# The last stage of an eight-core decoder kernel with another common order of its items

## The chip, the cores and the metric

The kernel runs on the 8 cores of one Trainium2 chip. Each core takes 2 of the 16 batch rows, called batch 0 and batch 1 below, and no core waits for another. The metric is the time on the device, in microseconds (us), of the slowest core. PE is TensorE, DVE is VectorE, ACT is ScalarE, POOL is GpSimd, SP is the queue that issues DMAs.

## The reference, cut to what matters

The input x is 16 x 256 x 128. Two layers follow one another, each with three sublayers; every sublayer reads a layer norm of x and adds its result to x. The stage that is changed computes the end of layer 0 (the feed-forward part, for batch 1 only) and all of layer 1 for batch 1, and for batch 0 the attention and what follows it.

```python
x = x + _L0_attn_ref(_layernorm(x), ...)            # Toeplitz mixing
x = x + _L0_xattn_ref(_layernorm(x), ctx_1024, ...) # 1601 keys
x = x + _L0_ffn_ref(_layernorm(x), ...)             # fp4-quantised linears: silu(gate) * up, then down
x = x + _L1_attn_ref(_layernorm(x), ...)            # h = lam * h + (1 - lam) * x_b, then a linear
x = x + _L1_xattn_ref(ctx_1024, ctx_1024, _layernorm(x), ...)
x = x + _L1_ffn_ref(_layernorm(x), ...)             # three linears, tanh

def _L1_xattn_ref(k, v, q, Wk, Wv, Wq, Wo):         # 16 heads of 8, causal, 256 queries and keys
    scores = jnp.where(causal, qp @ kp.T, -jnp.inf)
    out = softmax(scores, axis=-1) @ vp
    return out @ Wo.T
```

## The kernel before, in words

Three stages follow one another, each with its own instruction block per engine: `stage_first`, `stage_cross` (the attention over 1601 keys, with the first half of batch 0's later work in its gaps) and `stage_late`. `late_order()` returns one list of 144 items, and all five engines of `stage_late` walk the same list: each issues its share of an item and then goes on to its share of the next one that concerns it. So the list sets the order of work on every engine, and an engine that waits holds up everything that stands behind on it, whether or not that depends on the wait.

An item is a kind and a key. The key is (batch, ...). The kinds that matter, in the order of the data, with the line of the kernel before at which the engines work:

- `XTOK`, `XNORM`, `XAPPLY`, `XQUANT` 0 to 9: batch 1's tokens are transposed, normalised and quantised (DVE). `XQT` turns them back. `GATE` and `UP` are two products each (PE L1469); ACT takes an exponential and a copy of each gate, `SIGMOID` is a logarithm and an exponential on ACT and a product on DVE (L1694); DVE multiplies at `UP` (L1690). `HQUANT` 0 to 9 quantises the hidden layer (DVE from L559 to L576), `HQT` and `DOWN` finish the sublayer (DVE adds at L1697).
- `MEAN`, `VARIANCE`: a layer norm (0 before the recurrence, 1 before the attention, 2 before the last sublayer). `RIN`, `ROUT`: the recurrence. `QNATC`: the queries (ACT L1627); DVE splits them into bf16 parts (L1729 to L1737, the q split below). `QSTACKA`, `QSTACKB`: eight transposes each on PE (L1422) and one copy each, A by ACT (L1623) and B by DVE (L1723).
- The causal attention runs in four groups of four heads, key (batch, group, j). `CMAX`: PE writes a mask (L1430) and the scores (L1440), DVE takes the maximum of each row, negated (L1743), into the tile c_nmax; j = 0 and 1 are 256 wide, j = 2 and 3 are 512 wide, and PE makes them in pairs. After j = 3 POOL splits the maxima into three parts (L1800 to L1806). `CSHIFT`: PE transposes the queries with these parts (L1422), ACT copies them (L1631, tile Qs). `CEXP`: PE makes mask and scores again, transposed, and ACT exponentiates (L1639), also in pairs. `CVALUE`: eight products with the values (PE L1549, L1551); ACT copies the result for batch 0 (L1641), DVE for batch 1 (L1746). `CDEN`: one product (PE L1555), a logarithm and an exponential on ACT (L1645, L1647), and the normalisation, by POOL for batch 0 (L1789), by DVE for batch 1 (L1749). `COUT`: four products, one for each group, each waiting for its group's normalisation (PE L1559), and DVE's sum onto x (L1697).
- `FINAL` (three linears in one product; DVE scales at L1755), `TOKENS` (x turned; DVE copies at L1760), `TANH` and the store.

Except for `CVALUE`, every item that PE makes takes the next of five PSUM banks in turn, in the order of the list, so an item waits until the item five places ahead of it has been read out of its bank:

```python
i = where[kind, k] - len(ring)
if i >= 0:

    last = users[i]
    pe.wait_ge(late.freed[last[0]], late.at[last])
```

A dictionary `WAITS` puts dummy products on PE ahead of certain items (tile lwarm); it goes by items, not by places, and stays as it is. In the trace the memory of the tile Kst carries several tiles of the attention, so ACT's and DVE's writes to Kst at L1639 to L1649 and L1746 to L1760 are the exponentials, values, denominators and last results.

Of the kernel before, what the change touches and what calls it, by code (L numbers as in the profile page):

```python
# [22 lines left out]
B = ROWS // NCORES  # L23
# [599 lines left out]
RECUR, CAUSAL, FINISH = range(3)  # L623
# [18 lines left out]
def token_items(n):  # L642
    return [("XTOK", n), ("XNORM", n), ("XAPPLY", n)] + [("XQUANT", (n, k)) for k in range(QSTEPS)]


def gate_items(n):
    return [("XQT", n)] + [(kind, (n, k)) for kind in ("GATE", "UP", "SIGMOID") for k in range(TPC)]


def hidden_items(n):  # L650
    return [("HQUANT", (n, k)) for k in range(QSTEPS)]


def down_items(n):
    return [("HQT", (n, j)) for j in range(NSL)] + [("DOWN", n)]


def norm_items(n, use):
    return [("MEAN", (n, use)), ("VARIANCE", (n, use))]


def recurrence_items(n):
    return norm_items(n, RECUR) + [("RIN", n), ("ROUT", n)]


def query_items(n):
    return norm_items(n, CAUSAL) + [("QNATC", n), ("QSTACKA", n), ("QSTACKB", n)]


def causal_items(n):  # L670

    out = []
    for q in range(-2, QGROUPS + 2):
        if 0 <= q + 2 < QGROUPS:
            out += [("CMAX", (n, q + 2, j)) for j in range(4)]
        if 0 <= q < QGROUPS:
            out += [("CSHIFT", (n, q))] + [("CEXP", (n, q, j)) for j in range(4)]
        if 0 <= q - 1 < QGROUPS:
            out.append(("CVALUE", (n, q - 1)))
        if 0 <= q - 2 < QGROUPS:  # L680
            out.append(("CDEN", (n, q - 2)))
    return out + [("COUT", n)]


def last_items(n):
    return [("FINAL", n), ("TOKENS", n)]


def woven(*lists):

    spread = [((i + 0.5) / len(items), k, i) for k, items in enumerate(lists) for i in range(len(items))]
    return [lists[k][i] for _, k, i in sorted(spread)]
# [542 lines left out]


def late_order():


    tops = lambda q: [("CMAX", (0, q, j)) for j in range(4)]  # L1240
    exps = lambda q: [[("CSHIFT", (0, q))]] + [[("CEXP", (0, q, j)), ("CEXP", (0, q, j + 1))] for j in (0, 2)]
    one = lambda items: [[x] for x in items]
    flat = lambda lists: [x for items in lists for x in items]
    tokens, hidden, gates, down = token_items(1), hidden_items(1), gate_items(1), down_items(1)
    causal = causal_items(1)
    out = tokens[0:1] + [("CVAL", 1)] + tops(0) + tokens[1:3]
    out += flat(woven(one(tokens[3:]), exps(0))) + tops(1)[0:2]
    out += gates[0:5] + tops(1)[2:] + tops(2)[0:2] + gates[5:] + tops(2)[2:] + [("CVALUE", (0, 0))]
    out += flat(woven(one(hidden[0:8]), exps(1) + exps(2))) + hidden[8:]
    centre, variance, r_in, r_out = recurrence_items(1)  # L1250
    out += down[0:3] + tops(3)[0:2] + down[3:] + [centre] + tops(3)[2:] + [variance, r_in, ("CVALUE", (0, 1)), ("CDEN", (0, 0)), r_out]
    out += exps(3)[0]
    centre, variance, natural, *stacks = query_items(1)
    out += [centre, ("CVALUE", (0, 2)), variance, natural, ("CDEN", (0, 1))] + exps(3)[1] + exps(3)[2]
    out += stacks + [("CVALUE", (0, 3)), ("CDEN", (0, 2)), ("CDEN", (0, 3))]
    out += causal[0:8] + [("COUT", 0)] + causal[8:17] + norm_items(0, FINISH)[0:1] + causal[17:24] + norm_items(0, FINISH)[1:]
    out += last_items(0) + causal[24:]
    return out + norm_items(1, FINISH) + last_items(1) + [("TANH", n) for n in range(B)]


class Late:
# [621 lines left out]
def program(nc, a, out):  # L1883
    g = Shared()
    with ExitStack() as ctx:
# [12 lines left out]
        with nc.Block() as block:  # L1898
            @block.vector
            def _(dve):  # L1900
                for n, v in enumerate((LN_EPS, 1e-18, 1e-8, 1.0, LN_EPS ** 2, HD * LN_EPS)):
                    nc.vector.memset(g.eps[:, n:n + 1], v)

        order = late_order()
        all_items = late_in_cross() + order
        weights, quantizer = FfnWeights(nc, g, a, ctx), Quantizer(nc, g, ctx)
# [59 lines left out]
```

## Time and profile before

| | us |
|---|---|
| median of 3 runs | 346.82 (346.45 to 348.58) |
| the profiled execution's own time | 346.25 |
| its span, first to last instruction of the slowest core (core 2) | 344.3 |
| around the span | 1.95 |
| last stage on core 2, from PE's first item to the end of the span | 266.1 to 344.3 |

The profile shows one execution, on the slowest of its cores. Times are counted from the start of core 2's span. A row of the timeline gives the start, the duration, the engine, the line, the operation, what it writes and reads, how many instructions are merged in it, and in brackets how long the engine had been idle before it and which instruction ended that. The last stage begins at another moment on each core.

### The profile page before, as it was taken

To read this page: it belongs to the slowest core of one execution; us is meant where nothing else is said; L and a number is where in the kernel's file an instruction comes from. 1 tells how busy PE (TensorE), PEld (TensorE's weight loads), DVE (VectorE), ACT (ScalarE), POOL (GpSimd) and SP (SyncE) were. 2 spreads that over 40 slices of the span, in tenths; PEclk is the share of its full clock that TensorE was granted. 3 is DMA by queue.
4 is the path that set the end of the run, shared out by engine and by line. 5 is a ranking of instruction groups with operands and counts; after the bars stand their busy time and mean duration, and the time that the engine had idled before them with its cause. 6 is when DMAs were issued, how large, how long until landed. Compare 5 with 4: busy or idle time off the path is not lost. (4 is left out here: it accounts for less than half of the span.)

```text
span 343.9 us, 8998 instructions; the slowest of 8 cores (340.3 to 344.3 us)
## 1 busy us (share of the span) xinstructions
PE 295.7 (86%) x3049; PEld 140.7 (41%) x3049; DVE 226.6 (66%) x455; ACT 214.0 (62%) x354; POOL 79.5 (23%) x149
## 2 busy tenths in 40 slices
PE   7586998789889988999998899987997888888873
PEld 3245676536532333323334233323535344444442
DVE  0385964659788787788876997896224876346322
ACT  1165436555367868878795787978774455473653
POOL 5046319148101021010112252233000120214100
PEclk9988999899999999999999999999999999999997
DMA  7999322220322220000000000000000000000001
GB/s 130 300 310 294 122 72 107 102 106 37 97 76 104 103 103 5 0 3 2 0 2 3 2 4 0 2 3 0 3 2 0 3 2 1 2 0 4 2 0 31
DMA packets 6668, 18.39 MB, mean 53 GB/s; under 512 B 912, under 2 KB 2912, under 8 KB 6624
## 3 DMA queue, kind: packets, MB, share of 16 engines
q1 hardware_dynamic: 6128, 17.65, 15.9%
q8 instruction: 26, 0.43, 0.5%
q10 hardware_dynamic: 496, 0.16, 0.2%
q14 instruction: 18, 0.15, 0.1%
HBM read 15.91 MB, written 1.90 MB: 52 GB/s over the span
## 5 line engine op out<-in xcount | busy, mean ns | idle before, releaser
L1131 DVE TENSOR_REDUCE mpart<-banks 128x2 f32<-128x802 f32 x128 | 122.3, 990 | 23.3 <-PE banks L921 22.3
L1087 ACT ACTIVATE pT<-banks 128x1024 f32<-128x1024 f32 (+1 forms) x104 | 105.8, 1023 | 32.7 <-PE banks L934 31.9
L949 PE MATMUL acc<-pT,v 128*9 128x256 f32 (+1 forms) x832 | 64.4, 381 | 0.4 <-ACT accS L1081 0.2
L921 PE MATMUL banks<-Kst,Qu 64*128 64x401 f16 x256 | 42.1, 335 | 6.8 <-DVE mpart L1131 2.9
L934 PE MATMUL banks<-Qs,Kst 64*128 64x256 bf16 (+1 forms) x416 | 41.0, 274 | 4.0 <-ACT pT L1087 2.0
L934 PEld LDWEIGHTS banks<-Qs,Kst 64*128 64x128 f16 (+1 forms) x416 | 13.0, 95 | 49.4 <-issue 49.4
L921 PEld LDWEIGHTS banks<-Kst,Qu 64*128 64x128 bf16 x256 | 14.0, 93 | 30.0 <-issue 26.8
L949 PEld LDWEIGHTS acc<-pT,v 128*9 128x9 f32 (+1 forms) x832 | 12.4, 88 | 22.0 <-issue 21.4
L1743 DVE TENSOR_REDUCE c_nmax<-lring 128x2 f32<-128x256 f32 (+1 forms) x32 | 15.7, 549 | 7.5 <-PE lring L1440 7.3
L310 PE MATMUL pv<-wvc,xcols 128*128 128x256 f32 x64 | 17.9, 419 | 0.7 <-DVE vs L486 0.7
L486 DVE SCALAR_TENSOR_TENSOR vs<-pv,tscale,bvb 128x256 f32<-128x256 f32 x32 | 13.8, 476 | 6.1 <-PE pv L310 5.9
L1184 POOL TENSOR_TENSOR accS<-accS,rinv 128x256 f32<-128x256 f32 x7 | 5.1, 727 | 51.8 <-ACT rinv L1071 51.8
L425 ACT ACTIVATE vs<-vs 128x1024 f32<-128x1024 f32 x8 | 8.5, 1057 | 13.4 <-DVE vs L486 13.4
L1639 ACT ACTIVATE Kst<-lring 128x256 f32<-128x256 f32 (+1 forms) x32 | 13.7, 488 | 4.7 <-PE lring L1440 4.7
L450 DVE BATCH_NORM_STATS2 st<-xnat 128x6 f32<-128x128 f32 x36 | 7.3, 277 | 12.9 <-DMA xnat<-in_x_rows_dram 12.9
L167 POOL TENSOR_TENSOR kn<-kU,krs 128x512 f32<-128x512 f32 (+1 forms) x8 | 8.2, 1028 | 30.4 <-ACT krs L157 27.3
L310 PEld LDWEIGHTS pv<-wvc,xcols 128*128 128x128 f32 x64 | 12.4, 207 | 3.6 <-issue 1.9
L1430 PE MATMUL lring<-l_masks,identb 128*128 128x256 bf16 x64 | 12.2, 272 | 1.7 <-DVE c_nmax L1743 1.0
L1163 POOL TENSOR_TENSOR Qn<-emax,ezero 128x8 bf16<-128x8 f32 x8 | 1.8, 229 | 48.5 <-DVE emax L1136 48.5
L291 PE MATMUL pv<-identb 128*128 128x512 bf16 x34 | 10.2, 454 | 2.0 <-DVE identb L445 2.0
L1631 ACT COPY Qs<-lring 128x512 bf16<-128x512 bf16 x8 | 4.7, 584 | 11.2 <-PE lring L1422 11.2
L907 PE MATMUL acc<-identb 128*128 128x256 bf16 x69 | 11.3, 276 | 0.0
(337 smaller groups left out, 463.1 us busy)
## 6 DMA issues: line engine op xcount, KB each, us to landing
Kst<-kscr SPq DMA_DIRECT2D x32, 200.1 KB
xnat<-in_x_rows_dram SPq DMA_DIRECT2D x4, 512.0 KB, 12.4
xcols<-in_x_cols_dram SPq DMA_DIRECT2D x4, 512.0 KB, 15.3
ctxT<-in_ctx_cols_dram SPq DMA_DIRECT2D x2, 800.5 KB, 11.7
kscr<-khl SPq DMA_DIRECT2D x4, 400.2 KB
wt<-in_weights_dram SPq DMA_DIRECT2D x1, 576.0 KB, 18.4
cm<-in_const_mats_dram SPq DMA_DIRECT2D x1, 512.0 KB, 15.5
wt<-in_weights_dram SPq DMA_DIRECT2D x1, 320.0 KB, 3.7
```

The lines of the kernel that those rows point to most:

```text
L291: nc.tensor.matmul(pv[:, 0, :, :].rearrange("p k d -> p (k d)"), g.identb[:, :], g.identb[:, :].unsqueeze(1).broadcast_to([P, 4, P]), star ...
L310: ins = nc.tensor.matmul(pv[:, m % 2, k, :], xcols[:, 2 * m + k, :], wvc[:, :], start=True, stop=True)
L486: ins = v.scalar_tensor_tensor(out=vs[:, m // 2 % VSB, t % 4, :], in0=pv[:, m % 2, k, :], scalar=scale[:, t:t + 1], in1=bvb[:, :], op0=ALU ...
L907: mm(out, g.identb[:, :], g.identb[:, :].unsqueeze(1).broadcast_to([P, 2, P]), start=True, stop=True, skip_group_check=True)
L921: ins = mm(out[:, o, 0:UCOL], Qu[b][64 * o:64 * o + 64, 2 * q + i, P * half:P * half + P], keys.Kst[b][64 * o:64 * o + 64, 2 * q + i, 400 ...
L934: ins = mm(out[0:r, o, L * i:L * i + L], keys.Kst[b][64 * o:64 * o + 64, 2 * q + i, P * kt:P * kt + r], Qs[b][64 * o:64 * o + 64, 2 * q + ...
L949: ins = mm(acc[32 * i:32 * i + HD + 1, 0:L], keys.v9[b][0:r, kt, 4 * q + i, :], pT[s % PBUF][0:r, i % 2, L * (i // 2):L * (i // 2) + L], s ...
L1087: activation(pT[s % PBUF][0:r, :, :], two_banks("SCORES", s)[0:r, :, :], ACT.Exp).then_inc(exp_done, 1)
L1131: v.tensor_reduce(mpart[gr % 2][:, half, 2 * i:2 * i + 2, c], two_banks("PAIR", n)[:, :, 0:UCOL], AX.X, ALU.max)\
L1430: mm(part, identb, self.masks[:, mask, :].unsqueeze(1).broadcast_to([P, 2, P]), start=True, stop=False, skip_group_check=True)
L1639: activation(dst, src[:, 0:w], ACT.Exp).then_inc(self.exped, 1)
L1743: v.tensor_reduce(dst, src[:, 0:w].rearrange("p (i k) -> p i k", i=2), AX.X, ALU.max, negate=True).then_inc(self.maxed, 1)
```

## The change

`late_order()` now returns a list of the same 144 items, written out, in another order. No item, instruction of an item, buffer or wait rule is changed; what an item waits for in its bank follows from its new place. The lines of everything behind the function are smaller by 20. In the order of the list:

- Batch 0's first pair of maxima stands ahead of `XTOK`. `GATE (1, 1)`, `UP (1, 0)` and `UP (1, 1)` stand behind and between batch 0's maxima of groups 1 and 2, and both `SIGMOID` directly ahead of `HQUANT`. `CSHIFT (0, 2)` stands next to `CSHIFT (0, 1)`, and the exponentials of both groups are spread otherwise over `HQUANT`. `DOWN` stands ahead of `CMAX (0, 3, 0)`.
- `CDEN (0, 0)` stands behind `ROUT` and `CSHIFT (0, 3)`. `CDEN (0, 1)` and `CDEN (0, 2)` stand behind batch 0's last exponentials and ahead of `QSTACKA`; `CVALUE (0, 3)` stands between `QSTACKA` and `QSTACKB`; `CDEN (0, 3)` stands behind batch 1's first pair of maxima.
- `COUT 0` stands behind `CMAX (1, 1, 1)` instead of `CMAX (1, 1, 3)`. `CSHIFT (1, 0)` and batch 0's `MEAN` and `VARIANCE` stand ahead of or among batch 1's maxima of group 2, whose exponentials of group 0 follow them; the second pair of group 3's maxima stands behind `FINAL 0`, `TOKENS 0` and `CEXP (1, 1, 3)`.
- Batch 1's last denominators: `CSHIFT (1, 3)` ahead of `CVALUE (1, 1)`, `CDEN (1, 1)` ahead of `CVALUE (1, 2)`.

```diff
 def late_order():
-
-
-    tops = lambda q: [("CMAX", (0, q, j)) for j in range(4)]
...
-    out += stacks + [("CVALUE", (0, 3)), ("CDEN", (0, 2)), ("CDEN", (0, 3))]
-    out += causal[0:8] + [("COUT", 0)] + causal[8:17] + norm_items(0, FINISH)[0:1] + causal[17:24] + norm_items(0, FINISH)[1:]
-    out += last_items(0) + causal[24:]
-    return out + norm_items(1, FINISH) + last_items(1) + [("TANH", n) for n in range(B)]
+    return [('CMAX', (0, 0, 0)), ('CMAX', (0, 0, 1)), ('XTOK', 1), ('CVAL', 1), ('XNORM', 1), ('CMAX', (0, 0, 2)),
...
```

DVE at batch 1's gates, between the token quantisation and the hidden quantisation (c_nmax is batch 0's maxima, q_t the gate, l_h the hidden layer). Before:

```order
L1743 TENSOR_REDUCE c_nmax<-lring 128x2 x2
L1690 TENSOR_TENSOR q_t<-lring,q_t 128x352 x2
L1743 TENSOR_REDUCE c_nmax<-lring 128x2 x4
L1694 TENSOR_TENSOR l_h<-q_t,l_h 128x352 x2
L1743 TENSOR_REDUCE c_nmax<-lring 128x2 x2
L559 TENSOR_REDUCE q_top<-l_h 128x22 x2
```

After:

```order
L1723 TENSOR_REDUCE c_nmax<-lring 128x2 x6
L1670 TENSOR_TENSOR q_t<-lring,q_t 128x352
L1723 TENSOR_REDUCE c_nmax<-lring 128x2 x2
L1670 TENSOR_TENSOR q_t<-lring,q_t 128x352
L1674 TENSOR_TENSOR l_h<-q_t,l_h 128x352 x2
L559 TENSOR_REDUCE q_top<-l_h 128x22 x2
```

Four of batch 0's maxima now stand ahead of the first product with the gates, and the hidden quantisation follows directly on the products with the sigmoids.

ACT between batch 1's queries (L1627 before, L1607 after) and its stack copy (L1623, L1603); the rows with 128x256 and 128x512 "x2" are batch 0's last exponentials, the pairs L1645, L1647 (L1625, L1627) are denominators. Before:

```order
L1627 ACTIVATE Kst<-lring,l_tok_rs 128x128 x2
L1645 ACTIVATE Kst<-lring 128x256
L1647 ACTIVATE Kst<-Kst 128x256
L1639 ACTIVATE Kst<-lring 128x256 x2
L1639 ACTIVATE Kst<-lring 128x512 x2
L1623 COPY Qu<-lring 128x1024
L1641 COPY Kst<-lacc 128x256
L1645 ACTIVATE Kst<-lring 128x256
L1647 ACTIVATE Kst<-Kst 128x256
```

After:

```order
L1607 ACTIVATE Kst<-lring,l_tok_rs 128x128 x2
L1619 ACTIVATE Kst<-lring 128x256 x2
L1619 ACTIVATE Kst<-lring 128x512 x2
L1625 ACTIVATE Kst<-lring 128x256
L1627 ACTIVATE Kst<-Kst 128x256
L1625 ACTIVATE Kst<-lring 128x256
L1627 ACTIVATE Kst<-Kst 128x256
L1603 COPY Qu<-lring 128x1024
L1621 COPY Kst<-lacc 128x256
```

Two denominators instead of one stand ahead of the stack copy, and behind the exponentials.

DVE from its stack copy (L1723 before, L1703 after) to the sum behind batch 1's output product (the last row). Before:

```order
L1723 COPY Qu<-lring 128x1024
L1743 TENSOR_REDUCE c_nmax<-lring 128x2 x8
L1697 TENSOR_TENSOR xT<-lring,xT 128x256
L1743 TENSOR_REDUCE c_nmax<-lring 128x2 x8
L1755 SCALAR_TENSOR_TENSOR Kst<-lring,l_tok_rs,wp 128x128 x2
L1760 COPY Kst<-lring 128x256
L1746 COPY Kst<-lacc 128x256 x2
L1749 TENSOR_TENSOR Kst<-Kst 128x256
L1746 COPY Kst<-lacc 128x256
L1749 TENSOR_TENSOR Kst<-Kst 128x256
L1746 COPY Kst<-lacc 128x256
L1749 TENSOR_TENSOR Kst<-Kst 128x256 x2
```

After:

```order
L1703 COPY Qu<-lring 128x1024
L1723 TENSOR_REDUCE c_nmax<-lring 128x2 x6
L1677 TENSOR_TENSOR xT<-lring,xT 128x256
L1723 TENSOR_REDUCE c_nmax<-lring 128x2 x8
L1735 SCALAR_TENSOR_TENSOR Kst<-lring,l_tok_rs,wp 128x128 x2
L1740 COPY Kst<-lring 128x256
L1723 TENSOR_REDUCE c_nmax<-lring 128x2 x2
L1726 COPY Kst<-lacc 128x256 x2
L1729 TENSOR_TENSOR Kst<-Kst 128x256 x2
L1726 COPY Kst<-lacc 128x256 x2
L1729 TENSOR_TENSOR Kst<-Kst 128x256 x2
```

Batch 0's sum stands two maxima earlier, the last two maxima stand behind batch 0's last sublayer, and the copy of group 2's values stands behind the normalisation of group 1.

## Rows read from the trace of the kernel before

**Rows 1.** The cores: span and mean granted TensorE clock.

```profile
core 2: 344.3 us, clock 0.981
```

**Rows 2.** Stretches: length, busy time (instructions) of PE, PEld, DVE, ACT, POOL, granted clock, DMA.

```profile
316.20:330.40 14.20, 11.41 (x130) 6.24 (x130) 4.50 (x11) 10.19 (x25) 1.80 (x8) 1.00 0.01 2
```

**Rows 3.** The chain of waits from the q split on: start, duration, what it was.

```profile
303.80 0.77 DVE Qn L1733
...
307.40 0.63 PE lring L1555 x2
308.07 0.67 PE lring L1555 x2
...
316.05 0.14 issue
...
318.08 0.24 issue
...
332.11 0.43 DVE Kst L1746
...
335.06 0.69 PE lring L1559 x2
```

**Rows 4.** Timeline of PE: gate and up products.

```profile
275.71 2.60 PE L1469 MATMUL lring<-l_wgu,l_xqT 128*128 128x352 f32 x8 [0.28 <-ACT l_xqT L1593]
```

**Rows 5.** Timeline of DVE around the gates.

```profile
270.48 0.48 DVE L559 TENSOR_REDUCE q_top<-l_ytok 128x8 f32<-128x128 f32 x2 [0.18 <-DVE l_ytok L1672]
...
277.83 1.11 DVE L1690 TENSOR_TENSOR q_t<-lring,q_t 128x352 f32<-128x352 f32 x2 [2.52 <-PE lring L1469]
...
281.71 1.27 DVE L1743 TENSOR_REDUCE c_nmax<-lring 128x2 f32<-128x512 f32 x2
282.91 0.93 DVE L559 TENSOR_REDUCE q_top<-l_h 128x22 f32<-128x352 f32 x2
```

**Rows 6.** Timeline of POOL: a denominator beside the q split; a split of maxima.

```profile
303.70 0.73 POOL L1789 TENSOR_TENSOR Kst<-Kst 128x256 f32<-128x256 f32 x1 [4.60 <-ACT Kst L1647]
...
311.50 0.23 POOL L1800 TENSOR_TENSOR Qn<-c_nmax,c_zeros 128x8 bf16<-128x8 f32 x1 [0.77 <-DVE c_nmax L1743]
...
312.59 0.23 POOL L1806 TENSOR_TENSOR Qn<-c_nres,Qn 128x8 bf16<-128x8 f32 x1
```

**Rows 7.** Timeline of DVE: batch 0's q split, then batch 1's maxima.

```profile
261.01 0.29 DVE L1733 CAST Qn<-Kst 128x256 bf16<-128x256 f32 x1
...
309.28 3.81 DVE L1743 TENSOR_REDUCE c_nmax<-lring 128x2 f32<-128x256 f32 x8 [1.87 <-PE lring L1440]
...
314.09 1.95 DVE L1743 TENSOR_REDUCE c_nmax<-lring 128x2 f32<-128x256 f32 x4
```

**Rows 8.** Timeline of ACT in batch 1's attention.

```profile
303.46 1.62 ACT L1639 ACTIVATE Kst<-lring 128x256 f32<-128x256 f32 x4
306.26 1.01 ACT L1623 COPY Qu<-lring 128x1024 bf16<-128x1024 bf16 x1 [1.18 <-PE lring L1422]
...
315.02 0.59 ACT L1631 COPY Qs<-lring 128x512 bf16<-128x512 bf16 x1 [5.16 <-PE lring L1422]
316.17 0.66 ACT L1639 ACTIVATE Kst<-lring 128x256 f32<-128x256 f32 x2 [0.56 <-PE lring L1440]
...
328.69 1.70 ACT L1639 ACTIVATE Kst<-lring 128x256 f32<-128x256 f32 x4 [0.56 <-PE lring L1440]
```

**Rows 9.** Timeline of PE in batch 1's attention.

```profile
311.52 1.99 PE L1559 MATMUL lring<-Kst,wp 128*128 128x256 f32 x8
...
318.32 0.38 PE L1430 MATMUL lring<-l_masks,identb 128*128 128x256 bf16 x2 [0.36 <-ACT Kst L1639]
...
328.27 0.29 PE L1440 MATMUL lring<-Qs,Kst 64*128 64x128 bf16 x4 [1.22 <-ACT Qs L1631]
```

**Rows 10.** Timeline of PE early in the span.

```profile
28.55 0.41 PE L147 MATMUL pk<-ksq,cm 128*128 128x65 f32 x2 [2.43 <-ACT krs L154]
```

**Rows 11.** Stretch of PE early in the span: length, busy, granted clock, DMA.

```profile
30.00:40.00 10.00, 9.36 (x154) 0.83 0.57 191
```

More of the change, by code:

```diff
@@ L1237, in late_order @@
 def late_order():
-    tops = lambda q: [("CMAX", (0, q, j)) for j in range(4)]
[L1241 to L1254, printed above, removed]
@@ L1255, in late_order @@
-    out += stacks + [("CVALUE", (0, 3)), ("CDEN", (0, 2)), ("CDEN", (0, 3))]
-    out += causal[0:8] + [("COUT", 0)] + causal[8:17] + norm_items(0, FINISH)[0:1] + causal[17:24] + norm_items(0, FINISH)[1:]
-    out += last_items(0) + causal[24:]
-    return out + norm_items(1, FINISH) + last_items(1) + [("TANH", n) for n in range(B)]
+    return [('CMAX', (0, 0, 0)), ('CMAX', (0, 0, 1)), ('XTOK', 1), ('CVAL', 1), ('XNORM', 1), ('CMAX', (0, 0, 2)), ('CMAX', (0, 0, 3)), ('XAPPLY', 1), ('CSHIFT', (0, 0)), ('XQUANT', (1, 0)), ('XQUANT', (1, 1)), ('XQUANT', (1, 2)), ('XQUANT', (1, 3)), ('CEXP', (0, 0, 0)), ('CEXP', (0, 0, 1)), ('XQUANT', (1, 4)), ('XQUANT', (1, 5)), ('XQUANT', (1, 6)), ('XQUANT', (1, 7)), ('CEXP', (0, 0, 2)), ('CEXP', (0, 0, 3)), ('XQUANT', (1, 8)), ('XQUANT', (1, 9)), ('CMAX', (0, 1, 0)), ('CMAX', (0, 1, 1)), ('XQT', 1), ('GATE', (1, 0)), ('CMAX', (0, 1, 2)), ('CMAX', (0, 1, 3)), ('CMAX', (0, 2, 0)), ('CMAX', (0, 2, 1)), ('GATE', (1, 1)), ('UP', (1, 0)), ('CMAX', (0, 2, 2)), ('CMAX', (0, 2, 3)), ('UP', (1, 1)), ('SIGMOID', (1, 0)), ('SIGMOID', (1, 1)), ('CVALUE', (0, 0)), ('HQUANT', (1, 0)), ('CSHIFT', (0, 1)), ('CSHIFT', (0, 2)), ('HQUANT', (1, 1)), ('HQUANT', (1, 2)), ('HQUANT', (1, 3)), ('CEXP', (0, 1, 0)), ('CEXP', (0, 1, 1)), ('HQUANT', (1, 4)), ('CEXP', (0, 1, 2)), ('CEXP', (0, 1, 3)), ('HQUANT', (1, 5)), ('HQUANT', (1, 6)), ('CEXP', (0, 2, 0)), ('CEXP', (0, 2, 1)), ('HQUANT', (1, 7)), ('HQUANT', (1, 8)), ('HQUANT', (1, 9)), ('CEXP', (0, 2, 2)), ('CEXP', (0, 2, 3)), ('HQT', (1, 0)), ('HQT', (1, 1)), ('HQT', (1, 2)), ('DOWN', 1), ('CMAX', (0, 3, 0)), ('CMAX', (0, 3, 1)), ('MEAN', (1, 0)), ('CMAX', (0, 3, 2)), ('CMAX', (0, 3, 3)), ('VARIANCE', (1, 0)), ('RIN', 1), ('CVALUE', (0, 1)), ('ROUT', 1), ('CSHIFT', (0, 3)), ('CDEN', (0, 0)), ('MEAN', (1, 1)), ('CVALUE', (0, 2)), ('VARIANCE', (1, 1)), ('QNATC', 1), ('CEXP', (0, 3, 0)), ('CEXP', (0, 3, 1)), ('CEXP', (0, 3, 2)), ('CEXP', (0, 3, 3)), ('CDEN', (0, 1)), ('CDEN', (0, 2)), ('QSTACKA', 1), ('CVALUE', (0, 3)), ('QSTACKB', 1), ('CMAX', (1, 0, 0)), ('CMAX', (1, 0, 1)), ('CDEN', (0, 3)), ('CMAX', (1, 0, 2)), ('CMAX', (1, 0, 3)), ('CMAX', (1, 1, 0)), ('CMAX', (1, 1, 1)), ('COUT', 0), ('CMAX', (1, 1, 2)), ('CMAX', (1, 1, 3)), ('CSHIFT', (1, 0)), ('MEAN', (0, 2)), ('CMAX', (1, 2, 0)), ('CMAX', (1, 2, 1)), ('VARIANCE', (0, 2)), ('CMAX', (1, 2, 2)), ('CMAX', (1, 2, 3)), ('CEXP', (1, 0, 0)), ('CEXP', (1, 0, 1)), ('CMAX', (1, 3, 0)), ('CMAX', (1, 3, 1)), ('CSHIFT', (1, 1)), ('CEXP', (1, 0, 2)), ('CEXP', (1, 0, 3)), ('CEXP', (1, 1, 0)), ('CEXP', (1, 1, 1)), ('CSHIFT', (1, 2)), ('FINAL', 0), ('TOKENS', 0), ('CEXP', (1, 1, 2)), ('CEXP', (1, 1, 3)), ('CMAX', (1, 3, 2)), ('CMAX', (1, 3, 3)), ('CVALUE', (1, 0)), ('CEXP', (1, 2, 0)), ('CEXP', (1, 2, 1)), ('CEXP', (1, 2, 2)), ('CEXP', (1, 2, 3)), ('CSHIFT', (1, 3)), ('CVALUE', (1, 1)), ('CDEN', (1, 0)), ('CEXP', (1, 3, 0)), ('CEXP', (1, 3, 1)), ('CEXP', (1, 3, 2)), ('CEXP', (1, 3, 3)), ('CDEN', (1, 1)), ('CVALUE', (1, 2)), ('CVALUE', (1, 3)), ('CDEN', (1, 2)), ('CDEN', (1, 3)), ('COUT', 1), ('MEAN', (1, 2)), ('VARIANCE', (1, 2)), ('FINAL', 1), ('TOKENS', 1), ('TANH', 0), ('TANH', 1)]
```

## The prediction

> **What bounds the kernel now.** The change touches only the last stage, so I read the cores first [rows 1]: the slowest span is 344.3 us, the run's own time 346.25, so 1.95 lie around the span. The stage is 78 us of it and no engine is full in it: from 316.20 to 330.40, PE is busy 11.41 of 14.20 us and ACT 10.19 [rows 2], at full clock. What ends the stage is a chain that jumps between engines every half microsecond; the reader should follow the chain of waits [rows 3] and ask at each step whether the instruction was late because its data were late or because something else stood ahead of it on its engine. Three places show the second kind. PE makes two denominators from 307.40 to 308.74 [rows 3] while batch 1's first scores, whose stack copy by ACT ended at 306.26 + 1.01 = 307.27 [rows 8], stand behind them; DVE starts the maxima at 309.28 only [rows 7]. ACT then has nothing to do for 5.16 us until the first shift copy at 315.02 [rows 8]. And the cast of the q split takes 0.77 us [rows 3] where the same cast for batch 0 took 0.29 [rows 7]: POOL was normalising a denominator from 303.70 on [rows 6].
>
> **Method.** I walk the new list by hand, engine by engine, with durations from these rows, in the times of the trace of before; a head start already won is kept apart and added at the end. Prices: a 512-wide maximum 0.64 and a 256-wide one 0.335 (1.95 for two of each) [rows 7]; a split of maxima on POOL 311.50 to 312.82, about 1.35, with 0.27 ahead of it from the maxima's end at 309.28 + 1.95 = 311.23 [rows 6, 7]; four exponentials 1.62 to 1.70 [rows 8]; an output product of four 1.83 to 1.99 [rows 9]. Where PE waits for a bank, 0.24 from release to start (318.08 to 318.32) [rows 3]; the cheapest handover is 0.14 (from 316.05) [rows 3], the longest such idle time 0.36 [rows 9].
>
> **The start.** The first pair of maxima ahead of XTOK only exchanges two blocks on a busy DVE: the same work stands ahead of XAPPLY. I count it at nothing; its cover is DVE's own queue, and if that had a hole it would cost the two maxima, 0.7 us, at most.
>
> **The gates: +0.25 us.** DVE stood 2.52 us until the first up product came at 277.83 [rows 5]. PE starts the gates at 275.71 and needs 0.61 each [rows 4]. Now a 512-wide pair of maxima follows the first gate, so DVE starts at about 277.11, 0.72 earlier, with the same 5.08 us of work up to the hidden quantisation at 282.91 [rows 5]. About 0.2 is lost because the second gate takes the first one's bank and the products with the up columns come just in time, and 0.2 to 0.25 because the quantisation now follows directly on its own input: where it did so before, DVE stood 0.18 [rows 5]. Left: 0.25, with bounds of 0 and 0.6. ACT's second sigmoid ends at about 281.6, 0.3 ahead of DVE's need; 0.3 more there and it is on the path. POOL's split of group 2 now lies beside the products with the sigmoids.
> The Trainium skill (SBUF — State Buffer, Who interferes with whom) has a DVE instruction with two SBUF inputs share a port with POOL, and whichever starts first blocks the other wholly. By that rule four POOL steps of 0.23 could cost DVE up to 0.9 here and make this term -0.65; in this trace's one such meeting POOL was the slower, so I keep the rows' bound.
>
> **Up to the queries: 0.** DOWN ahead of the last maxima and the first denominator behind ROUT fill holes on PE and DVE. On ACT that denominator's exponential now ends at about 300.47, after the next MEAN is ready at 300.18; half of that is hidden by the values on PE, so the queries come 0.10 late.
>
> **The q split: +0.38.** POOL has no denominator left beside it (the next one starts at about 305.3), so the cast returns from 0.77 to 0.29 [rows 3, 7]: +0.48, less the 0.10. What is late next is ACT: its exponentials, started at about 302.78 (303.46 before [rows 8]) end at 304.40, two denominators follow until 305.89, and the stack transposes are ready at 305.89 too. The two meet; every further delay of the denominators would hit all of batch 1. Bounds of 0 and 0.5.
>
> **Batch 1's stacks to its last exponential: +1.99.** The stack copy ends at 306.90, and PE has only the values (0.78) and stack B between it and the first scores. DVE's copy of stack B ends at 307.82, so DVE starts the maxima at 307.78 instead of 309.28. The third denominator of batch 0 and the bank of stack B stretch the four maxima to 310.17 (311.23 before), so POOL's split ends at 311.80. COUT starts at 309.30 instead of 311.52 [rows 9] and its sum is done at 311.82; the pair of maxima that it has been put in front of is done at 313.21, no earlier than before. CSHIFT comes at 311.95 and ACT's shift copy at 312.44 instead of 315.02. Most of these 2.58 us are not kept: the exponentials of group 0 stand behind two pairs of group 2's maxima, and start at 315.30 instead of 316.17 [rows 8]. From there on ACT turns from one group to the next with fewer stops: exponentials of group 1 from 318.30, of group 2 from 321.98. The second pair of group 3's maxima, put behind batch 0's last product, ends at 321.93, so POOL's split ends at 323.55 and PE stands 1.2 us in front of CSHIFT; that is the new wait, with the values and the denominator of group 0 queued behind it. ACT's last exponential ends at 328.02; before, at 328.69 + 1.70 = 330.39 [rows 8]. That is 2.37, of which 0.38 are already counted. There are about a dozen waits for a bank in a row in this stretch: at 0.14 each it would be 1.2 better, at 0.36 each 1.4 worse. I take 0.24, to which the chain's rows are nearest.
>
> **The last denominators: -0.39.** Before, the last of COUT's products started at 335.06 [rows 3], 4.67 after the last exponential. Now the denominator of group 1 stands ahead of the values of group 2, and DVE copies those values only after it has normalised group 1: exponential of ACT at 328.85, normalised 329.37, copies 329.72 and 330.06, two denominators on PE from 329.86, the last normalisation at 332.93, the product at 333.08. That is 5.06 behind the exponential. (Before, DVE's copy at 332.11 [rows 3] waited in the same way, one group later.) From there on nothing is changed.
>
> **Sum.** 0.25 + 0.38 + 1.99 - 0.39 = 2.23 us. Against the profiled execution that is 346.25 - 2.23 = 344.0. The median of the runs shown, 346.82, lies 0.57 above it and would give 344.6; I say 344.3.
>
> **Rivals.**
> *A, more than forecast.* The waits for banks cost 0.14 and not 0.24, and the gates give all 0.6: 2.23 + 1.2 + 0.35 = 3.8, 342.6. For it: several handovers of the chain take 0.14; against it: each such wait is for two banks and the chain's longer ones are 0.24.
> *B, the gain is eaten by ACT ahead of the stack.* Two denominators now stand in front of the stack copy, with no slack. If they come late by 1 us (their products wait for a bank that the queries free, or the dummy products get in the way), the q split's 0.38 is gone and about 1.2 of the next term with it, since every later step hangs on the copy: a gain of 0.6, 345.9. Against it: the bank is free as soon as the queries are read, before the exponentials begin.
> *C, slower.* PE's stand in front of the last CSHIFT grows. Its place: the second pair of group 3's maxima waits for banks that batch 0's FINAL and the shift of group 2 must free, then DVE, POOL and PE follow one another. My walk has 2.2 us of gain behind it, so it decides once this pair ends 2.2 later than at 321.93, that is, if each of the dozen bank waits costs 0.42 instead of 0.24. At 0.6 each the kernel is 2.1 slower, 348.4. For it: all four steps are in a row; against it: no such wait in the trace is over 0.36 [rows 9].
> *D, the clock.* After PE stood 2.43 us early in the span [rows 10] the granted clock was 0.83 over the next 10 us [rows 11]; after the longest stand in batch 1's attention, 1.22 us [rows 9], it stayed at full speed [rows 2]. A stand over 2 us in front of CSHIFT would put the rest of PE's chain, some 6 us of products, at 1.2 GHz for part of the way: up to 6 us more, 350.
> The Trainium skill (TensorE: Matmul & The Clock Gate, Part 1) calls the throttled state the default, which activity releases; by it a list with a longer stand pays twice, and the trace agrees with 0.83 behind the 2.43 us. By rows my longest stand is 1.2.
>
> **How the numbers follow.** The forecast, 343.4 to 345.6, gets 0.64; A 0.19 (below 343.4); B 0.10; C 0.05; D 0.02. The range leaves out the far ends of A, C and D: 342.2 to 346.8. A measurement of this kernel can tell about 1% from no change, 3.5 us, so faster means below 343.35. That is nearly all of A and a little of the forecast: 0.22. Slower, above 350.3, has D and the far part of C: 0.04. The rest, 0.74, is within 1%.
>
> **What the profile of the changed kernel would show.** The hidden quantisation 0.25 earlier against the stage's start; the cast of the q split at 0.29; first maxima 1.5 and first shift copy 2.6 earlier than the gates' gain alone; first exponentials of batch 1 only 0.9 earlier; PE standing about 1.2 us in front of the last CSHIFT; 5.1 us from the last exponential to the last output product. I am wrong if the cast stays at 0.77, if the stack copy waits for denominators, or if PE's stand is 2 us or more.

## The result and the profile after

The changed kernel took 343.68 us, the median of 6 runs (343.08 to 344.27), against 346.32 for the kernel before, the median of 6 runs (344.54 to 348.58). The ratio is 0.9922, with a 95% interval of 0.9894 to 0.995: faster by 0.8%, that is by 2.6 us, and within the 1% that the prediction counts as no change. The profiled execution of the changed kernel took 343.68 us itself. The view of the cores has its slowest span, to be held against [rows 1]:

```profile
core 3: 342.1 us, clock 0.982
```

The stage that was changed begins at another moment on each core and in each run, so I measure it by itself, from PE's first item of the stage to the end of DVE's last instruction. Before, that is from 266.14 to 341.88, 75.74 us; after, from 266.25 (the first row of PE below) to 338.95 + 0.76 = 339.71 (the last row of DVE), 73.46 us. The stage is 2.28 us shorter, where the sum was 2.23. The medians differ by 0.36 more. Single runs scatter by more than that, and their stage begins between 265.8 and 268.6 us in the traces shown here, so all experiments are read by the length of the stage. That length hardly scatters: on the eight cores of one execution it is 75.74 to 75.78 before and 73.46 to 73.50 after, and in the experiments the cores agree as closely, but for two runs, where the text gives the spread.

The three timelines below have the columns of those before: start, duration, engine, line (smaller by 20 than before), operation, and in brackets the idle time ahead and what ended it. First DVE, which answers to [rows 5] and [rows 7]:

```profile
277.30 1.95 DVE L1723 TENSOR_REDUCE c_nmax<-lring 128x2 f32<-128x512 f32 x4 [1.88 <-PE lring L1420]
...
281.62 0.96 DVE L1674 TENSOR_TENSOR l_h<-q_t,l_h 128x352 f32<-128x352 f32 x2
282.75 0.95 DVE L559 TENSOR_REDUCE q_top<-l_h 128x22 f32<-128x352 f32 x2 [0.18 <-DVE l_h L1674]
...
303.69 0.29 DVE L1713 CAST Qn<-Kst 128x256 bf16<-128x256 f32 x1
...
304.43 0.29 DVE L1717 COPY Qn<-Qn 128x512 bf16<-128x512 bf16 x1
...
307.63 0.75 DVE L1723 TENSOR_REDUCE c_nmax<-lring 128x2 f32<-128x256 f32 x2
...
338.95 0.76 DVE L1744 TENSOR_TENSOR Kst<-Kst 128x256 f32<-128x256 f32 x2 [0.85 <-ACT Kst L1630]
```

Then ACT, which answers to [rows 8]:

```profile
305.33 0.42 ACT L1627 ACTIVATE Kst<-Kst 128x256 f32<-128x256 f32 x1
305.67 1.01 ACT L1603 COPY Qu<-lring 128x1024 bf16<-128x1024 bf16 x1
...
312.27 0.59 ACT L1611 COPY Qs<-lring 128x512 bf16<-128x512 bf16 x1 [3.25 <-PE lring L1402]
...
315.17 0.66 ACT L1619 ACTIVATE Kst<-lring 128x256 f32<-128x256 f32 x2 [0.60 <-PE lring L1420]
...
326.33 1.61 ACT L1619 ACTIVATE Kst<-lring 128x256 f32<-128x256 f32 x4
```

And PE, which answers to [rows 9]:

```profile
266.25 0.38 PE L1410 MATMUL lring<-l_masks,identb 128*128 128x256 bf16 x2 [1.27 <-PEq L882]
...
309.16 1.99 PE L1539 MATMUL lring<-Kst,wp 128*128 128x256 f32 x8
...
323.55 0.38 PE L1402 MATMUL lring<-identb,Qn 128*128 128x128 bf16 x4 [1.15 <-POOL Qn L1786]
```

The chain of waits at the end, which answers to the last rows of [rows 3] (DVE's copies of values, the denominators on PE, the last output product):

```profile
329.17 0.43 DVE Kst L1726
...
329.73 0.68 PE lring L1535 x2
...
332.90 0.68 PE lring L1539 x2
```

Read against the stage's start, these rows give the terms of the sum one after another:

| step, at its end | before | after | gained so far | this step | forecast |
|---|---|---|---|---|---|
| hidden quantisation starts | 16.77 | 16.50 | 0.27 | +0.27 | +0.25 |
| q split ends | 39.17 | 38.47 | 0.70 | +0.43 | +0.38 |
| batch 1's last exponential ends | 64.25 | 61.69 | 2.56 | +1.86 | +1.99 |
| last product of COUT starts | 68.92 | 66.65 | 2.27 | -0.29 | -0.39 |
| the stage ends | 75.74 | 73.46 | 2.28 | +0.01 | 0 |

Inside the third step the gain is mostly given back, as forecast. Batch 1's first maxima start at 41.38 of the stage instead of 43.14, its first shift copy at 46.02 instead of 48.88, but its first exponentials at 48.92 instead of 50.03: beyond the gates' 0.27 that is 1.49, 2.59 and 0.84 (forecast 1.5, 2.6 and 0.9). From there ACT turns over faster: from the start of the first exponentials to the end of the last it takes 12.77 us instead of 14.22. The stretch that answers to [rows 2] has nearly the same length with more of PE's and DVE's work in it (columns as there: PE 11.88 instead of 11.41, DVE 5.44 instead of 4.50 us busy):

```profile
315.17:329.40 14.23, 11.88 (x140) 5.89 (x140) 5.44 (x14) 9.69 (x23) 1.79 (x8) 1.00 0.01 2
```

### The profile page after: what moved, and what is told of

It reads as the page before. It is cut to its first block and busy times, and to the rows that moved or that the text cites. A ratio compares the mean times of both kernels' runs of the same rounds, so it can differ in the third digit from the quotient of the medians.

```text
span 342.1 us, 8998 instructions; the slowest of 8 cores (339.3 to 342.1 us)
## 1 busy us (share of the span) xinstructions
PE 296.6 (87%) x3049; PEld 139.8 (41%) x3049; DVE 225.7 (66%) x455; ACT 213.4 (62%) x354; POOL 79.3 (23%) x149
## 5 line engine op out<-in xcount | busy, mean ns | idle before, releaser
L1723 DVE TENSOR_REDUCE c_nmax<-lring 128x2 f32<-128x256 f32 (+1 forms) x32 | 16.1, 550 | 5.0 <-PE lring L1420 4.8
L310 PE MATMUL pv<-wvc,xcols 128*128 128x256 f32 x64 | 16.7, 393 | 1.0 <-DVE vs L486 1.0
L310 PEld LDWEIGHTS pv<-wvc,xcols 128*128 128x128 f32 x64 | 11.3, 189 | 3.8 <-issue 2.6
```

The lines of the kernel that those rows point to most:

```text
L310: ins = nc.tensor.matmul(pv[:, m % 2, k, :], xcols[:, 2 * m + k, :], wvc[:, :], start=True, stop=True)
L1723: v.tensor_reduce(dst, src[:, 0:w].rearrange("p (i k) -> p i k", i=2), AX.X, ALU.max, negate=True).then_inc(self.maxed, 1)
```

## The experiments

Every kernel below moves items of the list and nothing else, unless the text says more. `moved(out, items, ahead)` takes the items out and puts them directly ahead of another item. Line numbers are larger by 8 with one move than in the kernel that the run starts from, by 9 and 10 with two and three. "Stage" is the length defined above.

### Which parts earn the gain

**The denominator off the q split**, done alone on the kernel before:

```diff
+    out = moved(out, [('CDEN', (0, 1))], ('QSTACKA', 1))
```

> The kernel before, with one item moved: batch 0's denominator of group 1 (CDEN (0, 1)) behind batch 0's last exponentials, directly ahead of QSTACKA. Measured on the stage itself, from PE's first item to the end of DVE's last instruction: 75.74 us before. Theory, the cast in the q split was held up by POOL's normalisation beside it: the cast falls from 0.77 to about 0.29, the stack copy comes 0.4 to 0.5 earlier, the stage takes 75.3. Rival, the cast is slow for a reason of its own (what ACT or PE does then): it stays at 0.77 and the stage at 75.7.

The stage took 75.24, 0.50 less than before (346.36 us against 346.88, one run each). The second cast of the q split on DVE:

```profile
304.85 0.29 DVE L1741 CAST Qn<-Kst 128x256 bf16<-128x256 f32 x1
```

It is at 0.29 with nothing on POOL beside it, where it took 0.77 behind a normalisation that POOL had begun 0.10 earlier [rows 3, 6]. ACT's exponentials and PE's dummy products ran beside the cast in both kernels (303.46 and 303.56 before, 303.71 and 304.58 here), so they did not hold it. So the cast was held by POOL, and its 0.48 reach the end of the stage whole.

**Batch 0's last values and denominators back ahead of batch 1's scores**, in the changed kernel:

```diff
+    out = moved(out, [('CVALUE', (0, 3)), ('CDEN', (0, 2)), ('CDEN', (0, 3))], ('CMAX', (1, 0, 0)))
```

> The changed kernel, with batch 0's values of group 3 and its denominators of groups 2 and 3 put back behind both stacks and ahead of batch 1's first maxima. The stage of the changed kernel takes 73.46 us. Theory, the early first maxima are worth what they save: they come 1.1 to 1.2 later and the stage takes 74.3 to 74.7. Rival, ACT's turn from group to group hides the start: first maxima equally late, but the stage not over 73.7.

The stage took 74.21, 0.75 more than the changed kernel's. DVE's first maxima of batch 1:

```profile
308.23 2.61 DVE L1731 TENSOR_REDUCE c_nmax<-lring 128x2 f32<-128x256 f32 x6 [1.87 <-PE lring L1428]
```

They start 42.40 into the stage, 1.02 later; the first shift copy comes 0.59 later, the first exponentials 0.74, and that is what the end loses. About three quarters of a late start of the maxima are paid. Start and stage lie just below what was expected (1.1 to 1.2 and 74.3), but far from the rival's 73.7.

**COUT 0 back behind four pairs of maxima:**

```diff
+    out = moved(out, [('COUT', 0)], ('CSHIFT', (1, 0)))
```

> The changed kernel, with batch 0's output product put back behind the second pair of group 1's maxima. Theory, the output product ahead of that pair lets the sum, the mean and the first shift come early: the sum comes about 1.1 later, the first shift 0.4 later, the stage takes 74.0. Rival, the pair that comes earlier now pays for it: the stage stays within 0.2 of 73.46.

The stage took 74.45, 0.99 more: more than either theory gave. Two rows of PE, the pair of maxima that the product now follows and the mean behind batch 0's sum:

```profile
310.10 0.38 PE L1418 MATMUL lring<-l_masks,identb 128*128 128x256 bf16 x2 [0.49 <-DVE c_nmax L1731]
...
313.41 0.67 PE L1470 MATMUL lring<-xT,cm 128*128 128x256 f32 x2 [0.46 <-DVE xT L1685]
```

The pair stands 0.49 for its bank, the sum comes 1.20 later and the shift copy only 0.40. But PE stands 0.46 for the sum at MEAN, which comes 1.00 later, and the maxima of group 2, which nothing but the list ties to it, queue behind; the exponentials of group 0 behind those come 0.99 later. By these rows the price of COUT's place is paid at MEAN and not at the shift, where I had looked for it.

### The new waits

**The last denominators as before**, in the changed kernel:

```diff
+    out = moved(out, [('CDEN', (1, 1))], ('CVALUE', (1, 3)))
```

> The changed kernel, with batch 1's denominator of group 1 put back behind the values of group 2. Theory, the copy of group 2's values queued behind the normalisation of group 1 costs time at the end: from ACT's last exponential to the last output product 4.96 becomes 4.4, and the stage 72.9. Rival, ACT's logarithms and exponentials set the end, not DVE's copy: the stage stays within 0.1 of 73.46.

The stage took 72.93, 0.53 less. DVE's copy of group 2's values no longer stands behind the normalisation of group 1:

```profile
328.28 0.42 DVE L1734 COPY Kst<-lacc 128x256 f32<-128x256 f32 x1 [0.47 <-PE lacc L1539]
```

This part of the change costs 0.53; the forecast had 0.39.

**Work in PE's stand ahead of the last CSHIFT:**

```diff
+    out = moved(out, [('CVALUE', (1, 1))], ('CSHIFT', (1, 3)))
```

> The changed kernel, with batch 1's values of group 1 put ahead of the last CSHIFT, where PE stood 1.15 us for POOL's split. The stage of the changed kernel takes 73.46 us. Theory, what queued behind that CSHIFT on PE (the values, then the denominator of group 0, whose logarithm and exponential stand ahead of the last exponentials on ACT) is what the stand costs: the denominator comes 0.8 earlier and the stage takes 72.6. Rival, the split and the shift copy set the last exponentials: the stage stays within 0.1 of 73.46.

The stage took 72.54, 0.92 less. The stand shrank from 1.15 to 0.36, with the products of the values in it. The shift itself comes no earlier (57.31 into the stage, 57.30 in the changed kernel). What comes 0.92 earlier is the denominator of group 0, which queued behind the values and stands ahead of the last exponentials on ACT (58.36 into the stage instead of 59.28). PE, then ACT:

```profile
323.37 0.38 PE L1410 MATMUL lring<-identb,Qn 128*128 128x128 bf16 x4 [0.36 <-POOL Qn L1794]
```

```profile
324.42 0.38 ACT L1633 ACTIVATE Kst<-lring 128x256 f32<-128x256 f32 x1
```

**The pair of maxima that this stand waits for, two items earlier:**

```diff
+    out = moved(out, [('CMAX', (1, 3, 2)), ('CMAX', (1, 3, 3))], ('CEXP', (1, 1, 2)))
```

> The changed kernel, with the second pair of group 3's maxima ahead of the second pair of group 1's exponentials instead of behind it. Theory, the last split of POOL starts too late: the maxima end 0.7 earlier, PE stands 0.5 instead of 1.15 in front of the last CSHIFT, the stage takes 72.8. Rival, ACT was the bound there, and now gets its exponentials 0.8 later: the stage takes 73.5 to 74.2.

The stage took 72.79, 0.67 less, and the stand is 0.50:

```profile
324.67 0.38 PE L1410 MATMUL lring<-identb,Qn 128*128 128x128 bf16 x4 [0.50 <-POOL Qn L1794]
```

**All three together:**

```diff
+    out = moved(out, [('CMAX', (1, 3, 2)), ('CMAX', (1, 3, 3))], ('CEXP', (1, 1, 2)))
+    out = moved(out, [('CDEN', (1, 1))], ('CVALUE', (1, 3)))
+    out = moved(out, [('CVALUE', (1, 1))], ('CSHIFT', (1, 3)))
```

> The changed kernel with three moves at once: the second pair of group 3's maxima ahead of the second pair of group 1's exponentials, batch 1's values of group 1 ahead of the last CSHIFT, and the denominator of group 1 behind the values of group 2. Alone they took 0.67, 0.92 and 0.53 us off the stage's 73.46. Theory, the first two remove the same stand of PE and add up only in part: the stage takes 71.5 to 71.9 and the kernel is 3.8 to 4.3 us (1.1 to 1.2%) faster than before. Rival, ACT is the bound by then: the stage takes 72.2 or more.

The stage took 71.65, 1.81 less than the changed kernel's and 4.09 less than before. The time was 342.77 us (340.98 to 343.0, 6 runs) against 346.01 of the kernel before (345.04 to 347.23, 11 runs): a ratio of 0.9886, interval 0.9859 to 0.9913, that is 1.1% faster. The 3.24 us between the medians are less than the 3.8 that were expected and than the 4.09 of the stage; what makes the difference no run here shows. Against the changed kernel's 0.9922 the two intervals overlap, so there the stage's length is the evidence. PE, then ACT, at the place where PE stood 1.15:

```profile
323.25 0.40 PE L1412 MATMUL lring<-identb,Qn 128*128 128x128 bf16 x4
```

```profile
325.09 1.61 ACT L1629 ACTIVATE Kst<-lring 128x256 f32<-128x256 f32 x4
```

No idle time is left in front of CSHIFT, and the last exponentials start 58.66 into the stage instead of 60.08. The three gains alone add up to 2.12 (0.53, 0.92 and 0.67); the second and third are partly the same stand.

### The gates

**The gates in the order of before**, in the changed kernel (12 items, two GATE, two UP, six CMAX, two SIGMOID, are put ahead of `CVALUE (0, 0)` in their old order):

```diff
+    out = moved(out, [('GATE', (1, 0)), ('GATE', (1, 1)), ('UP', (1, 0)),
...
+        ('SIGMOID', (1, 1)), ('CMAX', (0, 2, 2)), ('CMAX', (0, 2, 3))], ('CVALUE', (0, 0)))
```

> The changed kernel, with the gates, the up products, the sigmoids and batch 0's maxima of groups 1 and 2 in the order of before. Theory, DVE's earlier start at the gates was worth 0.27: the hidden quantisation starts 16.77 after the stage's start instead of 16.50 and the stage takes 73.7. Rival, the time is given back at a later wait: the stage stays at 73.46.

Both theories missed: the stage took 76.05, 2.59 more. The hidden quantisation did start at 16.76, as before. PE, from the second shift of batch 0 to the first product of HQT:

```profile
286.08 0.38 PE L1410 MATMUL lring<-identb,Qn 128*128 128x128 bf16 x4 [1.95 <-POOL Qn L1794]
...
288.66 1.46 PE L1824 MATMUL lwarm<-identb 128*128 128x512 bf16 x3
...
291.44 1.90 PE L1824 MATMUL lwarm<-identb 128*128 128x512 bf16 x8
293.18 0.82 PE L1462 MATMUL lring<-cm,l_h 128*128 128x128 f32 x6
```

And stretches of PE (length, busy time, granted clock, DMA):

```profile
284.00:288.00 4.00, 2.05 (x18) 0.91 0.00 0
288.00:292.00 4.00, 4.00 (x23) 0.66 0.00 0
```

`CSHIFT (0, 2)`, next to `CSHIFT (0, 1)` in the new order, now stands 1.95 us for POOL's split of maxima that come late in the old order of the gates. Behind it the granted clock fell to 0.66, three dummy products took 1.46 instead of 0.82, and HQT started 25.69 into the stage instead of 23.07, no longer behind DVE, which was done at 290.65, but behind exponentials and dummy products.

These rows are of core 4, the slowest. All eight cores have the same stand of 1.95 us, but the clock fell behind it on five of them only, whose stages took 75.94 to 76.05; on cores 1, 2 and 5 it stayed up, and the stage took 74.57 or 74.58. The same rows of core 1:

```profile
284.75 0.38 PE L1410 MATMUL lring<-identb,Qn 128*128 128x128 bf16 x4 [1.95 <-POOL Qn L1794]
...
284.00:288.00 4.00, 3.25 (x29) 1.00 0.00 0
288.00:292.00 4.00, 3.20 (x24) 1.00 0.00 0
```

**Also the hidden quantisation with its shifts and exponentials in the order of before** (20 items ahead of `HQT (1, 0)`):

```diff
+    out = moved(out, [('HQUANT', (1, 0)), ('CSHIFT', (0, 1)), ('HQUANT', (1, 1)),
...
+        ('HQUANT', (1, 8)), ('HQUANT', (1, 9))], ('HQT', (1, 0)))
```

> The changed kernel, with the gates as in the run before it, and also the shifts and exponentials of batch 0's groups 1 and 2 and the hidden quantisation in the order of before. Theory, the 2.59 us that the old order of the gates cost came from the second shift of group 2, which stands next to the first and waits for a split that the old gates make late: with both old the stage takes 73.7, that is 73.46 and the 0.27 of the gates. Rival, the loss has another cause in the gates' old order: the stage stays at 75 or more.

The stage took 73.71, 0.25 more than the changed kernel's. So the gates and the places of the shifts are worth 0.25 together, and the new place of the shift is safe only with the new gates.

**The gates of before again, with eight dummy products in the stand:**

```diff
-        WAITS = {..., ("CSHIFT", (0, 1)): 3, ("CEXP", (0, 1, 0)): 3,
+        WAITS = {..., ("CSHIFT", (0, 1)): 3, ("CSHIFT", (0, 2)): 8, ("CEXP", (0, 1, 0)): 3,
```

> The changed kernel, with the old order of the gates as in the run that took 76.05 us, and 8 dummy products on PE ahead of the second shift, where PE stood 1.95 us. Theory, half of that run's loss is the queue and the rest the clock, which fell to half speed behind the stand: the clock stays at 1.00 and the stage takes 74.4 to 74.8. Rival, the stand alone did it: the stage stays at 75.8 or more, whatever the clock.

The stage took 74.59, 1.46 less than without the dummy products. The same two stretches of PE:

```profile
284.00:288.00 4.00, 3.78 (x29) 1.00 0.00 0
288.00:292.00 4.00, 4.00 (x30) 1.00 0.00 0
```

The clock stays at its upper level, on all eight cores, whose stages took 74.58 to 74.62. Of the 2.59 us, 1.46 were the clock and 1.13 the order on PE; the three cores of the run with the old gates on which the clock had stayed up (74.57 and 74.58) give the same split without these dummy products.

### The clock

**A long stand in front of the last CSHIFT**: the pair of maxima directly ahead of it.

```diff
+    out = moved(out, [('CMAX', (1, 3, 2)), ('CMAX', (1, 3, 3))], ('CSHIFT', (1, 3)))
```

> The changed kernel, with the second pair of group 3's maxima put off until directly ahead of the last CSHIFT, so that PE has nothing between them: the price of the slower rivals of the prediction. Theory, PE stands 3.2 us, the last exponentials come 2.0 later and the stage takes 75.4; the granted clock stays 1.00 up to the last output product. Rival, the clock falls to 1.2 GHz behind the stand, and the stage takes 1 to 5 us more than that, 76.4 or over.

The stage took 78.12, 4.66 more. PE stood 3.11 us:

```profile
325.31 0.59 PE L1410 MATMUL lring<-identb,Qn 128*128 128x128 bf16 x4 [3.11 <-POOL Qn L1794]
```

Stretches of PE ahead of it, with it, and behind it:

```profile
316.00:322.00 6.00, 5.75 (x66) 1.00 0.01 1
322.00:325.50 3.50, 0.39 (x7) 0.73 0.02 5
325.50:330.00 4.50, 4.50 (x34) 0.50 0.00 0
330.00:336.00 6.00, 5.87 (x46) 0.68 0.00 0
336.00:339.00 3.00, 2.13 (x8) 1.00 0.00 0
```

The clock fell from its upper level, 2.4 GHz, to the lower, 1.2 (0.50), for all of the 4.5 us behind the stand: the rival came about. It fell on all eight cores, but not for equally long; on the other seven the stage took 76.73 to 78.08.

**The same with 13 dummy products in the stand:**

```diff
-        WAITS = {..., ("CSHIFT", (0, 1)): 3, ("CEXP", (0, 1, 0)): 3,
+        WAITS = {..., ("CSHIFT", (0, 1)): 3, ("CSHIFT", (1, 3)): 13, ("CEXP", (0, 1, 0)): 3,
```

> The run with the last maxima put off until the last CSHIFT, which took 78.12 us with the clock at half speed behind PE's stand of 3.1 us, with 13 dummy products in that stand. Theory, the stand itself costs 2.0 and the clock the rest: the clock stays at 1.00 and the stage takes 75.3 to 75.6. Rival, the clock adds little since other engines set the path: the stage takes 77 or more.

The stage took 75.56 and the clock stayed up:

```profile
326.00:330.00 4.00, 3.80 (x45) 1.00 0.00 0
```

So the order itself costs 2.10 and the clock 2.56, and on the other cores, which took 75.55 to 75.60 with the dummy products, 1.2 to 2.5.

## Why the prediction came out as it did

The sum, 2.23 against 2.28 in the stage, came out within 0.05. That is partly luck, since errors of a tenth cancel (-0.13 on the stacks, +0.10 on the last denominators), and one step had a condition that I had not seen.

**The gates: forecast 0.25, measured 0.27, and 0.25 when undone with the shifts.** The term was right in size; the second figure holds for the gates and the shifts undone together. What I had not written down is that other moves lean on it. The prediction counted "Up to the queries" at 0 and did not price the place of `CSHIFT (0, 2)` next to `CSHIFT (0, 1)` at all; its cover is POOL's split of group 2's maxima being done in time, which the new order of the gates provides. Taken away, the loss is 1.1 by the order alone and 2.59 where the clock falls too, ten times the term. That is the step that was incomplete.

**The port of DVE and POOL.** In the changed kernel POOL's split of group 2 does meet DVE's products with the sigmoids at 281.62, which take 0.96 for two, as long as two products of this shape at 284.59 with POOL idle. POOL's steps were the longer ones: the second, beside these products, 0.29 where the same step takes 0.20 elsewhere:

```profile
284.59 0.96 DVE L567 TENSOR_TENSOR q_t<-l_h,q_inv 128x352 f32<-128x352 f32 x2
...
281.53 0.23 POOL L1780 TENSOR_TENSOR Qn<-c_nmax,c_zeros 128x8 bf16<-128x8 f32 x1 [1.36 <-DVE c_nmax L1723]
281.90 0.29 POOL L1782 TENSOR_TENSOR c_nres<-c_nmax,Qn 128x8 f32<-128x8 f32 x1
...
310.70 0.20 POOL L1782 TENSOR_TENSOR c_nres<-c_nmax,Qn 128x8 f32<-128x8 f32 x1
```

The Trainium skill (SBUF — State Buffer, Who interferes with whom) lets whichever of the two starts first hold the shared port for its whole instruction. The loss of up to 0.9 on DVE that I worked out from it did not come: POOL's first step, at 281.53, had begun 0.09 ahead of DVE, and DVE lost nothing that its rows show. The cast of 0.77 in the kernel before, begun 0.10 behind a POOL instruction of 0.73, does agree with that rule.

**The q split: forecast 0.38, measured 0.43; alone 0.50.** The mechanism is shown by the one-move experiment. What was feared behind it, ACT late for the stack copy (rival B), did not happen: the copy at 305.67 has no idle time ahead of it and follows directly on the denominator at 305.33, as in my walk, and it starts 0.70 after its transposes, as in the kernel before (304.97 to 305.67; 305.56 to 306.26 before).

**Stacks to the last exponential: forecast 1.99, measured 1.86, the largest error of size.** The places where the head start is won and lost came out within a tenth up to the first exponentials. Undoing two parts of it, batch 0's last values and denominators and COUT's place, costs 0.75 and 0.99, so together they would account for 1.74 of it if they add up; the two were not undone together. Where the second is paid, at MEAN, is not in my walk, which followed COUT's sum to the shift. The new stand in front of the last CSHIFT was forecast at 1.2 and is 1.15, and the experiments give its price: 0.92 with the values put into it.

**The last denominators: forecast -0.39, measured -0.29 by the table, 0.53 when undone.** The handover is as walked: 4.96 from the last exponential to the last product, forecast 5.06, before 4.67. From the last exponential to the end of the stage it is 11.77, and 11.20 with this part undone, where the kernel before had 11.49. In the new order of all the rest the old handover would thus have been 0.29 better than it was before; the table, which compares with the kernel before, hides that, and my term was worked out in the same way.

**The rivals.** A (3.8 us) did not occur. B did not occur, as said. C did not occur either, since the stand stayed at 1.15 us, but its mechanism is real: with the pair of maxima directly ahead of the shift the order costs 2.10 of stage. What spoke against C was misread: the prediction has no wait for a bank over 0.36 in the trace of before, but PE stood 0.50 there for DVE's maxima, and does so once in the changed kernel:

```profile
279.91 0.38 PE L1430 MATMUL lring<-l_masks,identb 128*128 128x256 bf16 x2 [0.50 <-DVE c_nmax L1743]
...
315.52 0.38 PE L1410 MATMUL lring<-l_masks,identb 128*128 128x256 bf16 x2 [0.50 <-DVE c_nmax L1723]
```

D was real too, and nearer than I had put it: I took a stand of over 2 us as its edge from one early row of the slowest core [rows 10, 11], and the clock fell behind 1.95 us on five cores of the gates' experiment; at 3.11 us it cost 2.56 on top of the order. The other cores of the kernel before would have shown that the length of the stand alone does not decide. Core 1 and core 4 make the same products early in the span and then both stand 1.76 us; behind it the clock fell on core 1 and not on core 4 (core 1 first):

```profile
60.99 0.67 PE L971 MATMUL banks<-xT,cm 128*128 128x256 f32 x2 [1.76 <-DVE acc L1124]
62.00:66.00 4.00, 3.81 (x10) 0.57 0.26 101
...
61.92 0.67 PE L971 MATMUL banks<-xT,cm 128*128 128x256 f32 x2 [1.76 <-DVE acc L1124]
62.00:66.00 4.00, 3.81 (x19) 1.00 0.26 103
```

The Trainium skill (TensorE: Matmul & The Clock Gate, Part 1) has the throttled state as the default that activity releases, and the traces agree: the same stand, filled with products that compute nothing, left the clock at 1.00.

The time, 343.68, lies inside the forecast's own range of 343.4 to 345.6, near its lower edge. Of the 0.6 by which it lies below 344.3, about 0.3 is the allowance that I made for the median of the first three runs, 346.82, where six runs give 346.32. (The rivals' times are not on one base: B's 345.9 has this allowance, C's 348.4 has not, A's 342.6 has a part of it; no argument hangs on that.)

What stays open: the moves that no experiment undid alone (the first pair of maxima ahead of XTOK, DOWN, ROUT's denominator). I counted them at nothing together, and the table leaves no more than a few tenths for them.

## What to carry to other kernels

Where engines walk one list in order, price a moved item by what queues behind it on its engine, not by its own successor: COUT's place was paid at a mean that happened to stand in front of unrelated maxima. A head start at the beginning of a chain is worth only what the next bank, sum or split lets through (here 2.59 us at the shift and 0.84 at the exponentials), and the experiment for it is to put work that is ready into the new stand, which took another 0.92 us off the stage, and 1.81 with two further moves. Before a move is counted at nothing, name the item that covers it; when that cover is moved too, the two can only be valued together.

## What the runs showed of the hardware that was not expected

A stand of PE lowered the granted clock behind it on some cores and not on others, with the same products and the same length of the stand: behind 1.95 us on five of eight cores (0.66 over one stretch of 4 us on the slowest, 1.46 us of stage), behind 1.76 us early in the kernel before on core 1 and not on core 4. Behind 3.11 to 3.13 us it fell on all eight, for 1.2 to 2.6 us of stage. Stands of 1.15 us (this kernel) and 1.22 us [rows 9] left the clock at 1.00 in the stretches around them. Dummy products in the stand, 8 or 13 of them, kept it at 1.00 on all eight cores and gave back 1.46 and 2.56 us on the slowest, though PE computed nothing more of use.
